# First tile's residual summed in PSUM by matmuls, its statistics and the second tile's front moved, and the input loads regrouped

### What is the reference?

```python
# x, ctx: (16, 256, 512) f32
def layernorm(x): ...                      # over the last axis, eps 1e-5
# wkv: a recurrence along the 256 positions of a sequence, per channel
#   num_t = exp(w) num_(t-1) + exp(k_t) v_t,  den_t likewise without v,  w = -exp(time_decay)
#   y_t   = (num_(t-1) + exp(u + k_t) v_t) / (den_(t-1) + exp(u + k_t)),  u = time_first
x = x + tanh(g_xattn) * wkv(k=layernorm(x), v=ctx)
h = layernorm(x)
logits = h @ gate_w.T                      # 8 experts, softmax, top 2, renormalised: combine (T, 8)
down   = einsum('td,ebd->teb', h, wd) + bd # 8 experts x 128
e_out  = einsum('teb,edb->td', gelu(down) * combine[:, :, None], wu) + combine @ bu
shared = gelu(h @ ws_d.T + bs_d) @ ws_u.T + bs_u
x = x + tanh(g_ffn) * (e_out + shared)
```

### What does the change do?

The inputs x, ctx and the small constants are laid side by side on the host in one array `rows` of 128 rows, so that x and ctx of a tile come in one DMA; down groups 0 and 2 are loaded ahead of the second tile's rows. In the first tile, x is placed in PSUM by a matmul with the identity, and the transposed y is added by matmuls against the identity times tanh(g_xattn), half by half; statistics and norm read the sum from PSUM, and ScalarE copies it to SBUF later. tanh of the gates is formed from exp(2g) on GpSimd, with no table of its own. The second tile's statistics, exp(k), the product with ctx (now on GpSimd) and the front transposes stand behind the first tile's norm and its first two down groups. In the last tile's predecessor, `up_plain(t, 5)` stands behind the transpose of the third group.

```diff
+AT_X = [0] + [C + N_SMALL + C + 2 * C * (t - 1) for t in range(1, NT)]
+AT_SMALL = C
+AT_CTX = [C + N_SMALL] + [AT_X[t] + C for t in range(1, NT)]
+ROW = C + N_SMALL + C + 2 * C * (NT - 1)
...
         def _(sp):
-            def load_x(t):
-                sp.dma_start(xs[:, t, :], x_d[t]).then_inc(x_in[t], 16)
-            def load_ctx(t):
-                sp.dma_start(cv[:, t, :], ctx_d[t]).then_inc(ctx_in[t], 16)
+            def load_rows(t):
+                at = slice(AT_X[t], AT_X[t] + 2 * C)
+                sp.dma_start(row[:, at], rows[:, at]).then_inc(rows_in[t - 1], 16)
             def load_down(g):
                 at = slice(GROUP_AT[g], GROUP_AT[g] + NC * GROUP[g])
...
                 sp.dma_start(wu_raw[:, at, :].rearrange("p n c -> p (n c)"),
                              w_up[:, PER_G * g * C:PER_G * (g + 1) * C]).then_inc(wu_in[g], 16)
-            load_x(0)
-            sp.dma_start(sm[:, :], smalls).then_inc(small_in, 16)
-            load_ctx(0)
-            load_x(1)
-            load_ctx(1)
+            sp.dma_start(xs(0), rows[:, 0:C]).then_inc(x0_in, 16)
+            at = slice(AT_SMALL, AT_CTX[0] + C)
+            sp.dma_start(row[:, at], rows[:, at]).then_inc(small_in, 16)
             sp.dma_start(bd_raw[:, :], bias_down).then_inc(bd_in, 16)
             load_down(0)
-            load_x(2)
             load_down(2)
+            load_rows(1)
             load_down(1)
+            load_rows(2)
             sp.dma_start(bu_raw[:, :], bias_up).then_inc(bu_in, 16)
-            load_ctx(2)
             load_up(0)
             load_up(1)
             sp.wait_ge(down_done, NG)
             load_up(2)
-            load_x(3)
-            load_ctx(3)
+            load_rows(3)
...
             def transpose_front(t):
-                pe.wait_ge(pv_done, parts_to(t))
+                if t == 1:
+                    pe.wait_ge(pv_pool_done, 1)
+                else:
+                    pe.wait_ge(pv_done, t + 1)
                 for half in range(2):
                     pe.wait_ge(nd_done, NC * (t - 1) + 2 * half + 2)
                     front_part(t, half, 1)
                     front_part(t, half, 0).then_inc(pT_done, 1)
+            def place_x0():
+                pe.wait_ge(x0_in, 16)
+                for h in range(2):
+                    nc.tensor.matmul(x1_half(h), ident, xs(0, h * C // 2, (h + 1) * C // 2), start=True, stop=False)
+            def add_y0(h):
+                pe.wait_ge(identg_done, 1)
+                pe.wait_ge(y_done, h + 1)
+                for i in range(2):
+                    last = nc.tensor.matmul(hT_ps[:, h, i * P:(i + 1) * P], nd[:, 0, 2 * h + i, 0, 0:P], identg[:, :],
+                                            start=False, stop=(i == 1))
+                last.then_inc(yT_done, 1)
             def transpose_y(t):
-                if t >= 1:
-                    pe.wait_ge(gelu_done, NG * (t - 1) + 2)
+                pe.wait_ge(gelu_done, NG * (t - 1) + 2)
                 for part, (a, b) in enumerate(CUTS[t]):
                     pe.wait_ge(y_done, cuts_to(t, part))
                     for c in range(a, b):
                         last = nc.tensor.transpose(down_ps[:, 1, c * P:(c + 1) * P], nd[:, t % 2, c, 0, 0:P], ident)
                 last.then_inc(yT_done, 1)
+            def transpose_normed0(h):
+                pe.wait_ge(norm_done, h + 1)
+                for i in range(2):
+                    c = 2 * h + i
+                    last = nc.tensor.transpose(down_ps[:, NG - 1 - h, i * P:(i + 1) * P], normed[:, c * P:(c + 1) * P],
+                                               ident)
+                last.then_inc(normT_done, 1)
...
             keep_warm(12, parts[:, 0:2, :, :].rearrange("p t k e -> p (t k e)").bitcast(F32))
             pe.wait_ge(small_in, 16)
             transpose_first()
-            keep_warm(26)
-            transpose_y(0)
-            keep_warm(13)
-            transpose_normed(0)
-            transpose_front(1)
+            place_x0()
+            keep_warm(21)
+            add_y0(0)
+            keep_warm(2)
+            add_y0(1)
+            keep_warm(6)
+            transpose_normed0(0)
+            transpose_normed0(1)
             down_high(0, 0)
+            down_rest(0, 0)
             down_high(0, 1)
             down_low(0, 0)
+            down_rest(0, 1)
             down_low(0, 1)
+            transpose_front(1)
             down_high(0, 2)
+            down_rest(0, 2)
             down_low(0, 2)
             transpose_h(0, 1)
             for t in range(NT):
                 if t >= 1:
                     for g in range(NG):
                         down_high(t, g)
+                        down_rest(t, g)
                         down_low(t, g)
                     transpose_h(t, 1)
                 if t == 0:
...
                         up_plain(t, i)
                     transpose_y(t + 1)
                     up_plain(t, 4)
-                    up_plain(t, 5)
+                    if t + 2 < NT:
+                        up_plain(t, 5)
                     transpose_shares(t)
                     transpose_h(t, 2)
                     if t + 2 < NT:
                         transpose_front(t + 2)
+                    else:
+                        up_plain(t, 5)
                     up_plain(t, 6)
                     up_plain(t, 7)
                     transpose_normed(t + 1)
...
+            def keep_x1():
+                act.wait_ge(yT_done, 2)
+                for h in range(2):
+                    nc.scalar.activation(xs(0, h * C // 2, (h + 1) * C // 2), x1_half(h),
+                                         ACT.Copy).then_inc(x1_act_done, 1)
...
-            nc.scalar.preload_act_table_set(EXP_TANH)
+            nc.scalar.preload_act_table_set(LN_EXP)
             act.wait_ge(small_in, 16)
             nc.scalar.activation(rate[:, :], sm[:, O_TD:O_TD + NC], ACT.Exp).then_inc(decay_step, 1)
+            nc.scalar.activation(e2g[:, :], sm[:, O_GX:O_GX + 2], ACT.Exp, scale=2.0).then_inc(e2g_done, 1)
             act.wait_ge(decay_step, 1)
             nc.scalar.activation(decay[:, :], rate[:, :], ACT.Exp, scale=-1.0).then_inc(decay_step, 1)
...
-            nc.scalar.activation(th2[:, :], sm[:, O_GX:O_GX + 2], ACT.Tanh).then_inc(tanh_done, 1)
-            nc.scalar.preload_act_table_set(LN_EXP)
-            act.wait_ge(tanh_done, 1)
-            for k, f in enumerate((-1.0, 0.5)):
-                nc.scalar.activation(tg[:, k:k + 1], th2[:, k:k + 1], ACT.Copy, scale=f).then_inc(tg_done, 1)
-            reciprocals(0, 0)
+            act.wait_ge(tg_step, 4)
+            nc.scalar.activation(identg[:, :], ident, ACT.Copy, scale=tg[:, 0:1]).then_inc(identg_done, 1)
             act.wait_ge(bd_in, 16)
             nc.scalar.activation(bd_hi[:, :], bd_raw[:, :], ACT.Copy).then_inc(bd_hi_done, 1)
             down_high(0, 0)
+            reciprocals(0, 0)
+            down_high(0, 1)
             reciprocals(0, 1)
-            down_high(0, 1)
+            down_negate(2, 0)
+            down_negate(2, 1)
             down_high(2, 0)
-            down_negate(2, 0)
             down_high(2, 1)
-            down_negate(2, 1)
-            exp_k(1)
+            norm_hi(0)
             down_high(1, 0)
             down_high(1, 1)
-            norm_hi(0)
+            exp_k(1)
+            keep_x1()
             nc.scalar.preload_act_table_set(GELU_TANH)
-            scan_copy(1, 0)
-            scan_copy(1, 1)
             gelu(0, 0)
             gate_tanh(0)
+            gelu(0, 1)
+            scan_copy(1, 0)
+            scale_h(0, 1)
+            h_out(0, 0)
+            scan_copy(1, 1)
             act.wait_ge(bu_in, 16)
             act.wait_ge(bu_zero, 1)
             nc.scalar.activation(bu[0:KB, :], bu_raw[:, :], ACT.Copy).then_inc(bu_hi_done, 1)
-            gelu(0, 1)
-            scale_h(0, 1)
-            h_out(0, 0)
             gelu(0, 2)
             nc.scalar.preload_act_table_set(LN_EXP)
...
+                    for h in range(2):
+                        dve.wait_ge(yT_done, h + 1)
+                        V.bn_stats(bn2[:, h, :], x1_half(h)).then_inc(bn2_done, 1)
+                    bn = bn2[:, 0:2, :].rearrange("p h s -> p (h s)")
+                else:
...
+                for part, (a, b) in enumerate(PARTS[t]):
+                    src = x1_half(part) if t == 0 else xs(t)
+                    V.tensor_scalar(normed[:, a * P:b * P], src, mv2[:, t, 0:1], rs2[:, t:t + 1], ALU.subtract,
+                                    ALU.mult).then_inc(norm_done, 1)
...
             shift1(0)
             decay_rows(0)
             weigh_ctx(0)
-            measure1(1)
             scan(0, 0)
             present(0, 0)
             scan(0, 1)
             present(0, 1)
             quotient(0, 0)
             quotient(0, 1)
+            stats2(0)
+            measure1(1)
+            norm(0)
             merge1(1)
-            residual(0)
-            stats2(0)
-            shift1(1)
-            measure1(2)
```

(122 more changed lines are left out.)

74 lines of the change are left out of this document (38 added, 36 removed).

### Where does the old version spend its time?

How to read it: one execution, slowest core, us unless ns; L and a number is a source line. 1 busy time by engine, 2 the same in 40 slices (tenths; PEclk the granted TensorE clock), 3 DMA queues, 4 the chain that set the end, 5 groups by cost and what they waited for, 6 DMA issues and landing times.

```text
span 94.0 us, 1396 instructions; the slowest of 8 cores (92.9 to 94.0 us)
## 1 busy us (share of the span) xinstructions
PE 85.6 (91%) x447; PEld 67.3 (72%) x447; DVE 70.7 (75%) x172; ACT 57.3 (61%) x119; POOL 13.1 (14%) x32
## 2 busy tenths in 40 slices
PE   5969994969999799999999999999996999999960
PEld 5968993949996346499964566998453579987830
DVE  5457998977989998797999769689856964646230
ACT  5137995999698994544789586368983322252000
POOL 4020044652030005202200020020002000200000
PEclk9999999999999999999999999999999999999999
DMA  0949999999900790000020000002000002000003
GB/s 2 257 109 334 276 324 284 326 373 299 186 18 3 204 334 20 0 7 0 31 80 0 0 0 0 0 0 112 7 0 0 3 0 112 0 0 0 0 0 112
DMA packets 3192, 8.96 MB, mean 95 GB/s; under 512 B 407, under 2 KB 818, under 8 KB 3186
## 3 DMA queue, kind: packets, MB, share of 16 engines
q1 hardware_dynamic: 2978, 8.09, 26.9%
q0 software_dynamic: 208, 0.80, 4.2%
HBM read 7.04 MB, written 1.05 MB: 86 GB/s over the span
## 4 chain that ended last, share of the span: by engine, by line
PE 61%; DMA 12%; DVE 10%; ACT 8%; SPq 3%; issue 1%; DVEq 0%; ACTq 0%
PE up_ps L362 22%; DMA wd_raw<-w_down 12%; PE down_ps L301 7%; PE down_ps L318 7%; PE down_ps L308 7%; PE hT_ps L335 4%; ACT wd_hi L523 3%; DVE wd_lo L783 3%; DVE nd L701 3%; PE up_ps L384 2%; PE up_ps L378 2%; PE up_ps L375 2%; PE front_ps L246 2%; PE down_ps L283 2%; PE down_ps L271 2%; ACT wd_lo L527 2%
## 5 line engine op out<-in xcount | busy, mean ns | idle before, releaser
L362 PE MATMUL up_ps<-wu_raw,h_all 128*128 128x512 f32 x54 | 25.5, 596 | 0.7 <-ACT h_all L509 0.7
L362 PEld LDWEIGHTS up_ps<-wu_raw,h_all 128*128 128x128 f32 x54 | 9.5, 190 | 7.9 <-issue 6.7
L496 ACT ACTIVATE act_h<-down_ps 128x384 f32<-128x384 f32 x12 | 5.9, 492 | 10.8 <-DVE lg L760 7.6
L318 PE MATMUL down_ps<-wd_lo,n_hi 128*128 128x384 f32 (+1 forms) x48 | 11.4, 345 | 0.0
L301 PE MATMUL down_ps<-wd_hi,n_hi 128*128 128x384 f32 (+1 forms) x48 | 10.8, 349 | 0.0
L308 PE MATMUL down_ps<-wd_hi,n_lo 128*128 128x384 f32 (+1 forms) x48 | 10.4, 338 | 0.0
L701 DVE TENSOR_TENSOR_SCAN nd<-decay_row,nd 128x516 f32<-128x516 f32 x8 | 9.8, 1225 | 0.6 <-ACT nd L466 0.4
L301 PEld LDWEIGHTS down_ps<-wd_hi,n_hi 128*128 128x128 f32 x48 | 8.6, 188 | 1.6 <-issue 1.5
L241 PE MATMUL up_ps<-sm 128*128 128x128 f32 x78 | 9.0, 275 | 0.0
L241 PEld LDWEIGHTS up_ps<-sm 128*128 128x128 f32 x78 | 8.9, 192 | 0.0
L308 PEld LDWEIGHTS down_ps<-wd_hi,n_lo 128*128 128x128 f32 x48 | 8.6, 188 | 0.0
(11 more groups left out here) (102 smaller groups left out, 145.1 us busy)
## 6 DMA issues: line engine op xcount, KB each, us to landing
wu_raw<-w_up SPq DMA_DIRECT2D x3, 768.0 KB, 14.2
wd_raw<-w_down SPq DMA_DIRECT2D x2, 768.0 KB, 12.7
xs<-x SPq DMA_DIRECT2D x4, 256.0 KB, 6.1
cv<-ctx SPq DMA_DIRECT2D x4, 256.0 KB, 6.3
wd_raw<-w_down SPq DMA_DIRECT2D x1, 784.0 KB, 8.3
wd_lo<-wd_raw POOLq DMA_DIRECT2D x1, 768.0 KB, 8.1
out<-xs SPq DMA_DIRECT2D x3, 256.0 KB, 2.0
out<-xs SPq DMA_DIRECT2D x2, 128.0 KB, 1.8
```

The source lines that it names most:

```text
L318: nc.tensor.matmul(acc, n_hi[:, c, :], wd_at(wd_lo, g, c), start=False, stop=False)
L362: mm = nc.tensor.matmul(up_ps[:, :], h_all[:, i, :], wu_raw[:, i, :], start=(i == 0), stop=(i == NH - 1))
L496: nc.scalar.activation(act_h[:, g, :, :].rearrange("p i b -> p (i b)"), down_ps[:, g, at:at + GROUP_H], ACT.Gelu).then_inc(gelu_done, 1)
```

### How long did it take before?

| what | value |
|---|---|
| timed runs | 95.27, 104.34, 104.53 us (median 104.34) |
| profiled execution, its own time | 95.94 us |
| its span, slowest core | 94.0 us (the 8 cores: 92.9 to 94.0) |
| granted TensorE clock, by core | 0.994 to 1.000 |
| busy: PE, PEld, DVE, ACT, POOL | 85.6, 67.3, 70.7, 57.3, 13.1 us |
| PE busy from 8.0 to 21.6 us (dummy matmuls among it) | 11.54 of 13.60 us |
| PE busy from 21.6 to 33.1 us (down and first up matmuls of tile 0) | 11.02 of 11.50 us |
| PE busy from 33.1 to 72.1 us | 38.91 of 39.00 us |
| share of the chain that ended last | PE 61%, DMA 12%, DVE 10%, ACT 8% |

### Faster or slower?

The kernel now needs 0.62% more time.

The changed kernel took 95.90 us (median of 6, 95.66 to 96.18). Against the undisturbed runs of the kernel before (95.27, 95.29, 95.51) the ratio is 1.0062, 95% interval 1.0034 to 1.0090: slower by 0.6%, 0.3 to 0.9 us. Three other times of the kernel before, 104.34 to 105.01 us, belong to its slower state and are left out. The forecast was 94.3 us.

The account below looks back on a forecast made before the run. Bounds: tile 0's chain up to its down matmuls before 21.6 us, TensorE after. An earlier scale of group 2 (0.7) plus the filled wait (0.4) take 1.1 us off 95.4: 94.3 us, range 92.7 to 95.9.

Parts of the forecast that it names:

- the second tile's quotient: Tile 1's quotient on VectorE: forecast to come 0.7 us earlier, together with the scale of group 2, at 31.8 us.
- the head start: Tile 0's first down matmul was to start at about 18.7 us instead of 21.61, 2.9 us earlier, most of it given back.
- The first scan: Second tile's scan: front transposes (0.9 us of TensorE) behind two down groups, so it starts at about 25.8 instead of 27.74 us.
- The third tile's statistics behind the scan: VectorE takes these up behind the second tile's scan, 0.69 and 0.35 us with their merge, formerly done in idle time.
- The quotient follows the scale of group 2: Second tile: the scale TensorE awaits until 32.53 us comes at 31.8, 0.7 us earlier, and tile 1's quotient with it.
- The filled wait: TensorE's wait at 72.77 us: the moved up matmul was to fill 0.43 of its 0.73 us.
- The other side: GpSimd's longer list or wider loads delay the second tile's front 1.5 us: 95.9 us, 97 with fallen clock; over 2% slower: 0.08.

### Why was the prediction wrong?

The forecast was 94.3 us, 1.1 us below the kernel before; measured were 95.90 us, 0.6% above it. The main cause: the change starts tile 0's down projection earlier, by 1.47 us, but makes the way from there to the second tile's quotient 1.93 us longer (12.72 instead of 10.79 us), and on the slowest core 2.95 us, because what it moves to VectorE's and ScalarE's queues behind that start stands ahead of the quotient. That the end hangs on it was measured: with ScalarE's second scan copy moved forward and the third tile's statistics left out the kernel took 94.86 us, ratio 0.9915 to the kernel before, against 1.0062 for the change. ScalarE's order alone was worth 0.75 us of it.

The forecast had seen that most of the head start is given back: it gave back 2.2 of 2.9 us. Against that, two steps failed. The head start was half of what was summed: 1.47 us, and 2.1 from slowest core to slowest core. And the accumulating DMA, taken to be ready, is late on the slowest core, where ScalarE's second scan copy stands behind it: 2.95 us were given back there, not 2.2. The second tile's quotient was to come 0.7 us earlier. By the medians of the cores it came 0.5 us later, and the head start, 1.4 us short, is the whole of that miss; from slowest core to slowest core it came 0.8 us later, half of the miss being the head start and half the way behind it. (The base, 95.4 us, was 0.1 us above the median of the undisturbed times.)

Point by point:

- *The head start.* This is the step that failed on every core. The forecast summed the chain from the end of tile 0's quotient on VectorE (15.75 us) over statistics, GpSimd's power, norm, transposes and high part to the first down matmul (18.7 us) as 2.95 us. It took 4.0 us, on all eight cores and in every kernel with the change. On core 5, the slowest, the quotient ends at 15.46 and the first down matmul starts at 19.47:

```profile
15.60 0.68 PE L288 MATMUL hT_ps<-identg,nd 128*128 128x128 f32 x4
...
17.27 0.56 POOL L1015 TENSOR_TENSOR rs<-ve,mhalf 128x1 f32<-128x1 f32 x1 [0.70 <-DVE ve L806]
...
17.87 0.99 DVE L814 TENSOR_SCALAR normed<-hT_ps,mv,rs 128x256 f32<-128x256 f32 x2
...
18.47 0.89 PE L305 MATMUL down_ps<-row,normed 128*128 128x128 f32 x4 [0.84 <-DVE normed L814]
...
18.94 0.84 ACT L540 ACTIVATE n_hi<-down_ps 128x256 fp32r<-128x256 f32 x2 [2.15 <-PE down_ps L305]
...
19.47 0.98 PE L335 MATMUL down_ps<-wd_hi,n_hi 128*128 128x392 f32 x4
```

  The norm starts only 2.4 us after the quotient (the addition on TensorE, the second half's statistics, the aggregate and the power stand between), and the first down matmul 1.6 us after that. Nor was 21.61 us, from which the forecast counted, the start on a core like any other. The same chain took 5.2 us on three cores of the kernel before, and on all eight in the trace of the kernel before with the up matmul alone reordered, whose early code is the same. On the five cores where the down weights had landed late it took 5.3 to 6.1 us, and 5.85 on the slowest, where ScalarE's splits stand behind this wait:

```profile
15.98 0.84 ACT L523 ACTIVATE wd_hi<-wd_raw 128x768 fp32r<-128x768 f32 x1 [0.95 <-DMA wd_raw<-w_down]
```

  So the chain became shorter by 1.2 us where no load was late; the median of 1.47 us holds some of the late loads too. Which part of the change shortened it (the residual in PSUM, the weights' order, the regrouped loads) no run tells; none was tried alone.
- *The first scan.* The forecast put it 7.1 us behind the first down matmul, 1.0 more than before, for the front transposes behind two down groups. It came 7.20 us behind, so the size was right, but in part by luck: GpSimd's product with ctx, taken as free where it ran, held one of VectorE's splits, 1.65 instead of 0.56 us, and with it the routing, whose gelu stands ahead of the scan copies on ScalarE. With the product left out as well as the second scan copy moved forward, the scan came 6.64 us behind, and the kernel took 0.5 us less than with the copy moved alone. The other 0.5 us of the delay are left for the transposes and the new order, which no run separates.
- *The third tile's statistics behind the scan* were seen, at 1.04 us; between the scans there are 2.93 us instead of 2.13.
- *The quotient follows the scale of group 2.* So the forecast said, and it holds on the seven cores without a late DMA, to 0.1 us; but VectorE's queue alone was followed, and ScalarE's, which stood level with it, was not. The change puts the second scan copy (0.83) and the copy of the up bias (0.62) behind the first `h_all` copy, which follows the last down group. The reciprocals need another table, and its load starts 1.03 us behind the start of the `h_all` copy in the kernel before, 2.12 in the changed one. ScalarE on core 1 of the kernel before:

```profile
27.65 0.49 ACT L509 ACTIVATE h_all<-hT_ps 128x384 f32<-128x384 f32 x1 [0.55 <-PE hT_ps L335]
28.17 0.49 ACT L496 ACTIVATE act_h<-down_ps 128x384 f32<-128x384 f32 x1
28.68 1.28 ACT L588 ACT_TABLE_LOAD   x1
29.98 0.42 ACT L475 ACTIVATE recip<-nd 128x256 f32<-128x256 f32 x1
```

of the changed kernel, the same core:

```profile
27.63 0.49 ACT L571 ACTIVATE h_all<-hT_ps 128x384 f32<-128x384 f32 x1 [0.82 <-PE hT_ps L375]
28.02 0.83 ACT L520 ACTIVATE nd<-front_ps,s_old 128x256 f32<-128x256 f32 x2
28.73 0.62 ACT L648 ACTIVATE bu<-bu_raw 64x512 fp32r<-64x512 f32 x1
29.25 0.48 ACT L558 ACTIVATE act_h<-down_ps 128x384 f32<-128x384 f32 x1
29.75 1.28 ACT L650 ACT_TABLE_LOAD   x1
31.04 0.42 ACT L529 ACTIVATE recip<-nd 128x256 f32<-128x256 f32 x1
31.49 0.42 ACT L531 ACTIVATE recip<-recip 128x256 f32<-128x256 f32 x1
```

and VectorE of the changed kernel there:

```profile
26.42 1.24 DVE L763 TENSOR_TENSOR_SCAN nd<-decay_row,nd 128x516 f32<-128x516 f32 x1
27.58 0.66 DVE L716 BATCH_NORM_STATS2 bn<-row 128x6 f32<-128x512 f32 x1
28.27 0.18 DVE L720 BATCH_NORM_AGGREGATE mv<-bn 128x2 f32<-128x6 f32 x1
...
28.56 0.87 DVE L772 SCALAR_TENSOR_TENSOR nd<-front_ps,s_new,nd 128x256 f32<-128x256 f32 x2
29.35 1.22 DVE L763 TENSOR_TENSOR_SCAN nd<-decay_row,nd 128x516 f32<-128x516 f32 x1
...
31.40 0.55 DVE L869 TENSOR_TENSOR act_h<-act_h,share 128x384 f32<-128x384 f32 x1
31.94 0.43 DVE L782 TENSOR_TENSOR nd<-nd,recip 128x256 f32<-128x256 f32 x1
```

The quotient (31.94) starts 2.19 us behind the table load (29.75), and does so on all eight cores. VectorE's own chain (statistics from 27.58 on, second scan at 29.35, scale at 31.40) would have let it start just 0.1 us earlier. On the slowest core the load stands at 31.00 and the scale ends at 32.75, but the quotient starts at 33.20. That is why neither repair alone shortened the way from first down matmul to quotient by more than 0.1 us on cores without a late DMA (12.64 us with the scan copy moved forward, 12.73 with the statistics left out, against 12.72), and the two together by 0.7.
- *The slowest core.* The second step that failed: the forecast took the accumulating DMA to be ready. The change issues it some 3 us earlier (15.3 to 16.0 us on the eight cores instead of 18.3 to 19.3), but it takes 10.4 to 12.2 us instead of 7.9 to 8.9, so that by issue plus duration it lands just 0.6 us earlier by the median (26.65 instead of 27.28) and at 27.9 on the slowest core, against 27.4 on the slowest core before. Since the scan copy stood behind the last down group, the 0.7 us wait for it went into the second tile's chain too: its second scan comes 3.46 us behind the first there, and 2.93 elsewhere. With the copy moved ahead a core with nearly the same wait took 0.87 us less from first down to quotient, and the kernel 0.75 us less, while the cores without the wait gained 0.08. The timed executions have no trace, but their spans agree: the slowest core's fell by 0.6 us, the median core's by 0.2. That a late DMA was behind each slowest core is argued from the one profile of each kernel.
- *The filled wait*, TensorE's 0.73 us for h in tile 2's up projection, was sized at 0.43 us, the length of the up matmul put into it. In the changed kernel and in the kernel before with this alone the wait is gone on all cores; alone it took 94.45 us, ratio 0.9896 (0.9801 to 0.9991). The step missed that the move works twice: TensorE has 0.43 us more to do behind the transposes, and these, and the copy that it waits for, come 0.43 us sooner, which is 0.86 us against a wait of 0.73.
- *The other side.* The forecast named GpSimd's longer list as the way to 95.9 us, by making the second tile's front 1.5 us late. The time was that by luck: GpSimd had a part of 0.5 us, but through VectorE's split and not through the front, whose transposes waited for nothing (the product was done at 23.54 us on core 1, and they start at 24.47 behind TensorE's own work). The clock, the other part of that side, did not fall: it was 0.994 to 1.000 on every core.

### What carries over to other kernels?

An earlier start on one engine pays as far as the next join (the first point where work needs the results of several queues), and the work that was moved behind the start pays its length there: sum the path from the moved start to that join on each in-order queue, table loads included, not on the busiest queue alone. Where two queues reach the join within 0.1 us of each other, repair of one shows next to nothing, and only both together tell. Work put behind a wait for a DMA inherits its worst core, since the slowest core is the time; and read the start of a stage on all cores, not on the slowest alone: what made it the slowest, here a late load, may not be there the next time.

### What did the runs show of the hardware?

The accumulating DMA of GpSimd's queue (768 KB) took 7.9 to 8.9 us on the eight cores when issued at 18.3 to 19.3 us and 10.4 to 12.2 us when issued at 15.3 to 16.0. From 14 to 20 us of the changed kernel the queues show (packets, MB, share of 16 engines):

```profile
q1 hardware_dynamic: 458, 1.93, 98.1%
q0 software_dynamic: 64, 0.01, 0.9%
```

On this core, the slowest, it was issued at 15.63 us and for over 4 us moved next to nothing, while the loads' queue filled the engines; from 20 to 24 us it moved 0.58 MB, as those loads thinned. The Trainium skill (DMA: Bandwidth & Descriptors, "Queues, rings and completion order") says that each engine takes turns between the queues that have work, packet by packet. The trace does not show equal turns here; whether the descriptors were not ready or the turns unequal, no run tells.

A GpSimd product of 128 x 512 f32 took 1.70 us and stretched a VectorE subtraction that ran beside it from 0.56 to 1.65 us, on all eight cores of every kernel that had it.
